# Reordering the first layer's token, norm and weight work in a fused attention and feed-forward kernel

### Which function is being tuned?

```python
x = x + cosine_attention(layernorm(x), ctx)     # the change is here
x = x + quantised_ffn(layernorm(x))             # global max |.| over all tokens, weights in 4-bit blocks
x = x + attention(layernorm(x), ctx)            # 8 heads
x = x + mixture_of_experts(layernorm(x))        # 8 experts, top 2

def cosine_attention(visual, text):             # both of the same batch
    v = visual @ Wv.T + bv                      # 64 wide
    t = text @ Wt.T + bt
    dots = v @ t.T
    return dots / max(|v| |t|, 1e-8)

def lpbq_dequant(w):                            # blocks of 32
    s = max(max|block| / 7, 1e-12)
    return clip(round(w / s), -8, 7) * s
```

### What was edited?

The first deviations are taken by ScalarE's square root and VectorE's reciprocal in place of GpSimd's power. VectorE normalises the first half before it takes the statistics of the second. TensorE turns the first half, then runs 5 warm-up calls (15 instead of 18 stand ahead of it), then makes the text product, the visual product of the first half, and the turn of the second half; the sums of squares follow. ScalarE's order follows TensorE's; the copies of the weight integers go behind all norm products. VectorE makes the weight integers behind both cosines, and GpSimd multiplies by the weight scales behind both additions. The semaphores of the norms become one for each of the three steps, and the third sum of squares has another bank of PSUM.

```diff
-        NSQ_BANKS = (1, 2, 4)
+        NSQ_BANKS = (1, 2, 3)
...
-        WARM = {"first loads": 18, "second layer norm": (4, 4), "token integers": 7, "up scale": 6,
+        WARM = {"first loads": 15, "first tokens": 5, "second layer norm": (4, 4), "token integers": 7, "up scale": 6,
...
-            def rstd_pow(k):
-
-                b = slice(k * HB, (k + 1) * HB)
-                pool.wait_ge(var_ready, k + 1)
-                g.tensor_tensor(out=rstd[:, b], in0=mv[:, b, 1], in1=minus_half[:, b], op=ALU.pow).then_inc(rstd_ready, 1)
-
...
-            rstd_pow(0)
-            rstd_pow(1)
...
             add_cosines(0)
-            back_to_scale(0)
             add_cosines(1)
-            back_to_scale(1)
-            back_to_scale(2)
+            for w in range(3):
+                back_to_scale(w)
...
-            pe.wait_ge(ld["small0"], 16)
-            pe.wait_ge(ld["ctxT"], 16)
-            for h in range(2):
-                mm(ps[rows_of(h), 0, :], s0("WtT", C), text[:, :, h, :], start=True, stop=True).then_inc(t_ps, 1)
-
...
             turn_tokens(0)
+            keep_clock_up(7, WARM["first tokens"])
+            pe.wait_ge(ld["small0"], 16)
+            pe.wait_ge(ld["ctxT"], 16)
+            for h in range(2):
+                mm(ps[rows_of(h), 0, :], s0("WtT", C), text[:, :, h, :], start=True, stop=True).then_inc(t_ps, 1)
+            visual(0)
+            turn_tokens(1)
             pe.wait_ge(halves_ready, 1)
             pe.wait_ge(tsq_ready, 1)
             squared_norms(tsq, range(HB), 0)
-            visual(0)
-            turn_tokens(1)
+            visual(1)
             pe.wait_ge(vsq_ready, 1)
             squared_norms(vsq, range(0, 2), 1)
             text_rows(0)
-            visual(1)
-            pe.wait_ge(t_ready, 1)
-            pe.wait_ge(norm_ready, 1)
-            dot_products(0)
+            text_rows(1)
             pe.wait_ge(vsq_ready, 2)
             squared_norms(vsq, range(2, 4), 2)
-            text_rows(1)
-            pe.wait_ge(norm_ready, 2)
+            pe.wait_ge(t_ready, 1)
+            dot_products(0)
+            pe.wait_ge(norm_ready[2], 1)
             dot_products(1)
...
-            act.wait_ge(ld["small0"], 16)
-            act.wait_ge(t_ps, 2)
-            af(tsq[:, :], ps[:, 0, :], ACT.Square, bias=s0("bt", P)).then_inc(tsq_ready, 1)
...
+            deviations(0, 1)
             take_tokens(0)
+            deviations(1, 2)
+            act.wait_ge(ld["small0"], 16)
+            act.wait_ge(t_ps, 2)
+            af(tsq[:, :], ps[:, 0, :], ACT.Square, bias=s0("bt", P)).then_inc(tsq_ready, 1)
+            square_visual(0)
+            take_tokens(1)
             af(tT[:, :], ps[:, 0, :], ACT.Identity, bias=s0("bt", P)).then_inc(t_ready, 1)
             norms(0)
-            square_visual(0)
-            take_tokens(1)
+            square_visual(1)
             norms(1)
-            norm_products(0, 2)
-            square_visual(1)
-            norm_products(2, HB)
-            weights_back(0)
+            norm_products(0, HB)
             norms(2)
-            weights_back(1)
             norm_products(HB, NB)
-            weights_back(2)
+            for w in range(3):
+                weights_back(w)
             act.wait_ge(ld["ctxT"], 16)
             af(ctxT_hi[0:C, :], ctxT[:, :], ACT.Copy).then_inc(ctxT_hi_ready, 1)
-            deviations(0)
+            deviations(0, 3)
...
-            for h in range(2):
+            def first_stats(h):
                 dve.wait_ge(ld[f"x{h}"], 16)
                 for b in range(h * HB, (h + 1) * HB):
                     i = token_stats(b)
                 link(i)
                 norm_stats(h * HB, (h + 1) * HB)
-            for b in range(NB):
-                if b % HB == 0:
-                    dve.wait_ge(rstd_ready, b // HB + 1)
-                normalise(b).then_inc(xn_ready, 1)
+
+            def reciprocal_deviations(h, n):
+                dve.wait_ge(std_ready, n)
+                link(v.reciprocal(rstd[:, h * HB:(h + 1) * HB], std[:, h * HB:(h + 1) * HB]))
+
+            for h in range(2):
+                first_stats(h)
+                reciprocal_deviations(h, h + 1)
+                for b in range(h * HB, (h + 1) * HB):
+                    normalise(b).then_inc(xn_ready, 1)
...
-            for w in range(2):
-                link(weight_maxima(w))
-                weight_scales(w)
+            link(weight_maxima(0))
+            take_visual(0)
+            weight_scales(0)
+            link(weight_maxima(1))
             reciprocal_norms(0)
-            take_visual(0)
-            n = mark(weight_maxima(2))
+            weight_scales(1)
             reciprocal_norms(1)
-            dve.wait_ge(dve_done, n)
+            link(weight_maxima(2))
+            take_visual(1)
             weight_scales(2)
-            weight_integers(0)
-            take_visual(1)
-            weight_integers(1)
+            reciprocal_norms(2)
...
             cosines(0)
-            reciprocal_norms(2)
-            weight_integers(2)
             cosines(1)
+            for w in range(3):
+                weight_integers(w)
             second_stats(0)
             second_stats(1)
```

More of the change, by code:

```diff
@@ L132, in xattn_ffn_two_layers @@
         dve_done, halves_ready = sem("dve_done"), sem("halves_ready")
-        var_ready, rstd_ready, xn_ready = sem("var_ready"), sem("rstd_ready"), sem("xn_ready")
+        var_ready, xn_ready = sem("var_ready"), sem("xn_ready")
         t_ps, tsq_ready, t_ready = sem("t_ps"), sem("tsq_ready"), sem("t_ready")
-        nsq_ps, norm_ready, rn_ready, cos_ready = sem("nsq_ps"), sem("norm_ready"), sem("rn_ready"), sem("cos_ready")
+        nsq_ps, norm_ready, rn_ready = ([sem(f"{name}_{k}") for k in range(3)] for name in ("nsq_ps", "norm_ready", "rn_ready"))
+        cos_ready = sem("cos_ready")
         cos_added = sem("cos_added")
@@ L340, in squared_norms @@
                     i = mm(ps[:, NSQ_BANKS[n], k * P:(k + 1) * P], sq[:, k * P:(k + 1) * P], halves[:, :], start=True, stop=True)
-                i.then_inc(nsq_ps, 1)
+                i.then_inc(nsq_ps[n], 1)
             def visual(g):
@@ L351, in text_rows @@
             def text_rows(g):
-                pe.wait_ge(rn_ready, 1)
+                pe.wait_ge(rn_ready[0], 1)
                 for j in range(HB):
@@ L376, in _ @@
             text_rows(0)
-            visual(1)
-            pe.wait_ge(t_ready, 1)
-            pe.wait_ge(norm_ready, 1)
-            dot_products(0)
+            text_rows(1)
             pe.wait_ge(vsq_ready, 2)
             squared_norms(vsq, range(2, 4), 2)
-            text_rows(1)
-            pe.wait_ge(norm_ready, 2)
+            pe.wait_ge(t_ready, 1)
+            dot_products(0)
+            pe.wait_ge(norm_ready[2], 1)
             dot_products(1)
             pe.wait_ge(ld["watt"], 16)
-            pe.wait_ge(norm_ready, 3)
             for f in range(2):
@@ L661, in norms @@
             def norms(k):
-                act.wait_ge(nsq_ps, k + 1)
+                act.wait_ge(nsq_ps[k], 1)
                 out = norm_place(norm, k).rearrange("p (g h j) -> p g h j", g=2, h=2) if k == 0 else (
                     norm_place(norm, k).rearrange("p (h j) -> p h j", h=2))
-                af(out, norms_of(k), ACT.Sqrt, bias=nsq_min[:, 0:1]).then_inc(norm_ready, 1)
+                af(out, norms_of(k), ACT.Sqrt, bias=nsq_min[:, 0:1]).then_inc(norm_ready[k], 1)
             def weights_back(w):
@@ L674, in norm_products @@
                 act.wait_ge(rt_ps, g + 1)
-                act.wait_ge(rn_ready, 2 + g)
+                act.wait_ge(rn_ready[1 + g], 1)
                 for b in range(b0, b1):
@@ L678, in norm_products, with deviations @@
                        ).then_inc(cosr_ready, 1)
-            def deviations(g):
-                act.wait_ge(var_ready, 3 + g)
+            def deviations(g, n):
+                act.wait_ge(var_ready, n)
                 af(std[:, g * HB:(g + 1) * HB], mv[:, g * HB:(g + 1) * HB, 1], ACT.Sqrt).then_inc(std_ready, 1)
@@ L709, in _ @@
                    ).then_inc(AB_ready, 1)
-            deviations(1)
+            deviations(1, 4)
             take_values(0)
@@ L904, in _ @@
                 norm_stats(h * HB, (h + 1) * HB)
-            for b in range(NB):
-                if b % HB == 0:
-                    dve.wait_ge(rstd_ready, b // HB + 1)
-                normalise(b).then_inc(xn_ready, 1)
+            def reciprocal_deviations(h, n):
[6 more added lines that the diff above has]
+                    normalise(b).then_inc(xn_ready, 1)
             def reciprocal_norms(k):
-                dve.wait_ge(norm_ready, k + 1)
-                v.reciprocal(norm_place(rn, k), norm_place(norm, k)).then_inc(rn_ready, 1)
+                dve.wait_ge(norm_ready[k], 1)
+                v.reciprocal(norm_place(rn, k), norm_place(norm, k)).then_inc(rn_ready[k], 1)
             def take_visual(g):
@@ L989, in block_max @@
```

(3 more changed lines are left out.)

### Where does the old version spend its time?

The page is one execution under the profiler, slowest core; times in us unless marked ns, Lnnn a source line. Parts: engine busy times, 40 slices in busy tenths (PEclk is TensorE's granted clock), DMA queues, the critical chain, the costliest instruction groups (busy, mean ns, idle before and its releaser), DMA issues.

```text
span 110.2 us, 1884 instructions; the slowest of 8 cores (109.2 to 110.2 us)
## 1 busy us (share of the span) xinstructions
PE 101.9 (93%) x678; PEld 87.4 (79%) x678; DVE 81.2 (74%) x225; ACT 70.1 (64%) x146; POOL 22.1 (20%) x36
## 2 busy tenths in 40 slices
PE   5998999979999998999889899999999997999991
PEld 5994769878687997998777667677787795999990
DVE  5859786898999999898419849958766774483342
ACT  5004789486887999897157389684463916775740
POOL 7033009903498700000116100000000000200000
DMA  2999999999700000000000000000000000000000
GB/s 56 210 272 345 297 306 325 336 345 335 271 37 6 3 0 0 0 0 6 0 0 0 3 0 0 0 0 6 0 0 0 0 0 0 0 6 0 0 0 24
DMA packets 1704, 8.78 MB, mean 80 GB/s; under 512 B 192, under 2 KB 576, under 8 KB 1312
## 3 DMA queue, kind: packets, MB, share of 16 engines
q1 hardware_dynamic: 1552, 8.61, 25.2%
q10 hardware_dynamic: 144, 0.07, 0.3%
HBM read 8.61 MB, written 0.07 MB: 79 GB/s over the span
## 4 chain that ended last, share of the span: by engine, by line
PE 53%; DVE 31%; ACT 5%; issue 5%; POOL 4%; DVEq 0%; ACTq 0%; POOLq 0%
PE ps L316 9%; DVE amax L1034 7%; PE ps L617 7%; PE ps L625 6%; DVE max_cols L1122 4%; PE ps L524 3%; PE ps L525 3%; PE ps L526 3%; PE ps L533 3%; POOL xs L271 3%; PE ps L535 3%; PE ps L534 3%; DVE act L1055 2%; DVE act L1082 2%; DVE sq L1049 2%
## 5 line engine op out<-in xcount | busy, mean ns | idle before, releaser
L316 PE MATMUL ps<-ones 128*128 128x128 f32 x220 | 29.3, 294 | 1.3 <-POOL minus_half L243 1.3
L316 PEld LDWEIGHTS ps<-ones 128*128 128x128 f32 x220 | 28.4, 210 | 1.4 <-POOL minus_half L243 1.3
L839 ACT ACTIVATE E<-ps 128x512 f32<-128x512 f32 x16 | 9.7, 606 | 7.3 <-PE ps L526 6.6
L1131 DVE TENSOR_TENSOR P_lo<-E,P_hi 128x512 fp32r<-128x512 f32 x16 | 10.9, 689 | 4.1 <-ACT P_hi L841 3.9
L855 ACT ACTIVATE hid<-ps,small 128x128 f32<-128x128 f32 x32 | 9.1, 371 | 4.4 <-PE ps L617 4.4
L1122 DVE TENSOR_REDUCE max_cols<-ps 128x1 fp32r<-128x1024 f32 x8 | 9.4, 1216 | 2.8 <-PE ps L490 2.8
L617 PE MATMUL ps<-x4T,w 128*128 128x128 f32 x64 | 8.6, 278 | 0.4 <-DVE x4T L1181 0.4
L625 PE MATMUL ps<-w,hid 128*128 128x128 f32 x64 | 8.3, 275 | 0.0
L617 PEld LDWEIGHTS ps<-x4T,w 128*128 128x128 f32 x64 | 7.8, 192 | 0.6 <-DVE x4T L1181 0.6
L1034 DVE TENSOR_REDUCE amax<-ps 128x1 f32<-128x512 f32 x12 | 7.9, 687 | 0.0
L625 PEld LDWEIGHTS ps<-w,hid 128*128 128x128 f32 x64 | 7.7, 192 | 0.0
(11 more groups left out here) (211 smaller groups left out, 219.2 us busy)
## 6 DMA issues: line engine op xcount, KB each, us to landing
w<-w_dram SPq DMA_DIRECT2D x2, 2048.0 KB, 22.5
watt<-watt_dram SPq DMA_DIRECT2D x1, 1792.0 KB, 13.0
wf<-wf_dram SPq DMA_DIRECT2D x1, 576.0 KB, 7.9
xs<-x_dram SPq DMA_DIRECT2D x2, 256.0 KB, 4.7
b<-b_dram SPq DMA_DIRECT2D x1, 512.0 KB, 25.5
ctxT<-ctxT_dram SPq DMA_DIRECT2D x1, 384.0 KB, 6.7
ctx<-ctx_dram SPq DMA_DIRECT2D x1, 384.0 KB, 14.4
small<-small_dram SPq DMA_DIRECT2D x1, 88.0 KB, 13.5
```

Of the source, the lines that this page charges most:

```text
L316: mm(ps[:, bank, 0:P], ones[:, :], ones[:, :], start=True, stop=True)
L839: i = af(E[:, t, :], o, ACT.Exp, scale=SM_SCALE)
L1131: v.tensor_tensor(P_lo[:, t, :], E[:, t, :], P_hi[:, t, :].bitcast(fp32), ALU.subtract).then_inc(lo_dve, 1)
```

### What were the times without the change?

| | us |
|---|---|
| median of 3 runs | 112.11 |
| lowest, highest of them | 111.92, 121.61 |
| the profiled execution's own time | 111.99 |
| its span (slowest of 8 cores) | 110.2 |
| spans of the 8 cores | 109.2 to 110.2 |

### What happened to the run time?

The edit cost 2.4% of the run time.

The changed kernel takes 114.87 us (median of 8 runs, 114.75 to 115.01) against 112.19 us for the kernel before: ratio 1.0241, 95% interval 1.0217 to 1.0264. It is 2.7 us slower.

The account below looks back on a forecast made before the run. It took the last statistics ahead of the second layer norm as the bound: cosines at about 18.2 plus 4.2 us of VectorE work end near 22.4, 0.7 us late, counted as 0.6. Forecast 112.7 us, 111.7 to 113.6 (8 in 10).

Parts of the forecast that it names:

- the sum: VectorE from the second cosines on, busy without a gap: 3 x 0.55 + 2 x (0.89 + 0.40) = 4.2 us.
- the end of the last statistics ahead of the second layer norm: First layer's end on VectorE: what it gains or loses should reach the kernel's end nearly in full; 21.72 us before.
- The way to the cosines: First layer, up to the second cosines' end: later text product, no weight work between cosines; 18.75 to about 18.2 us.
- the start of the text product: TensorE, first layer: warm-up calls and four transposes ahead of it move its start from 8.5 to some 9.3 us.
- the weight integers had lain in gaps: VectorE in the kernel before: it waits for GpSimd's second cosine addition, and the weight integers lie in gaps.
- three integers at 0.55 us each: VectorE, between the second cosines and both sets of statistics: all three weight integers, 0.55 us each.
- near 22.4: End of the last statistics: cosines at about 18.2 plus 4.2 us, 0.7 us late, counted as 0.6 us.
- 2.58: Both sets of statistics on VectorE after the integers, reckoned as 2 x (0.89 + 0.40) us.
- The strongest way to the other side: First layer: text product starts at 8.4 us as before, second cosines end at 17.2, time 111.8 us; no separate chance given.

### Why was the prediction wrong?

The prediction was 112.7 us, with a range of 111.7 to 113.6, and 0.91 for a time within 2%. The direction was right, and the place too: it said that the end of the last statistics ahead of the second layer norm sets the time, and that the three weight integers, now in front of them, would make VectorE late. The size was wrong, by one term of the sum, and by one loss for which the sum had no term.

**The way to the cosines came out near, on the cautious side.** The prediction moved the start of the text product from 8.5 to 9.3 us; it is 9.21. (The terms that it names, four more warm-up passes at 0.2 us and 0.5 us of transposes, make 9.8; what it took off for a faster later pace was a judgement, and the ten later passes did take 0.13 us each, the first thirty 0.22.) It carried the end of the second cosines from 18.75 to 18.2; it is 17.68. Neither the weight part nor the rest does this alone. The second cosines start at 17.17 to 18.06 us on the eight cores of the kernel before and at 16.49 to 17.00 in the changed kernel; with the weight part undone they start at 17.41 to 17.91, with the weight part alone at 17.13 to 17.60. The prediction also said that the weight integers had lain in gaps, while its own rows show one of them, 0.55 us, in the chain ahead of the first cosines.

**The step that failed: three integers at 0.55 us each.** That price was read where GpSimd stood idle or was the one to wait. In their new place the integers run beside GpSimd's second addition of cosines and its products with the weight scales, and take 566, 1620 and 1179 ns: 3.13 us in the chain instead of 1.65. With GpSimd's additions and scale products cut to a sixteenth of their columns, and VectorE's program unchanged, they took 543 to 608 ns each, the statistics ended at 21.47 us instead of 23.22, and the kernel took 112.37 us against 112.85 for the kernel before (ratio 0.9977, interval 0.9941 to 1.0014). So the main cause of the loss is that VectorE's integers and GpSimd's additions and scale products hold each other up. With the integers at 0.55 us the chain is 17.68 + 1.65 + 2.41 for the two sets of statistics with their gaps = 21.7, the end of before: the rest of the change would have paid for the move.

The Trainium skill says in "SBUF — State Buffer", section "Who interferes with whom", that a VectorE instruction with two inputs in SBUF contends with a GpSimd instruction that reads SBUF, and that the one that issues first has the shared port for its whole instruction while the other blocks. The trace agrees: the integers read the weights and the reciprocal scales from SBUF, the additions and scale products read two SBUF operands as well, and the records of the changed kernel end in turn. GpSimd's first addition ends about as the first integer begins, and takes 1.27 us; the first integer takes 0.57. The second addition, begun during that integer, takes 1.53 us, the second integer, begun during that addition, 1.62, the first scale product, begun during that integer, 1.15 (0.83 in the kernel before), and the third integer, begun during that product, 1.18. That each waits for the whole instruction ahead is inferred from these lengths; no record shows the wait itself.

The same meeting was there in the kernel before, and hidden. Its third integer started at 16.70 and took 0.53 us, and GpSimd's first addition started at 16.78 and took 1.58 us, where its second took 1.26:

```profile
16.70 0.53 DVE L933 TENSOR_TENSOR wf_i<-wf,wf_rs 128x384 int16<-128x384 f32 x1
16.78 1.58 POOL L271 TENSOR_TENSOR xs<-xs,cosr 128x512 f32<-128x512 f32 x1 [7.45 <-DVE cosr L953]
...
19.11 1.26 POOL L271 TENSOR_TENSOR xs<-xs,cosr 128x512 f32<-128x512 f32 x1
```

There GpSimd was the one held up, and VectorE had idle time behind the integer.

**What was not foreseen: the pause costs TensorE its clock.** The sum put nothing down for it. While VectorE is late, TensorE waits 1.8 us for the normalised tokens, where it waited 0.6 before, and has already waited up to 1.0 us for GpSimd just ahead of it. In the profiled execution the granted clock then fell from 1.00 to 0.50 (2.4 to 1.2 GHz) on two of the eight cores, and there the turn of the tokens took 1.12 us instead of 0.66. In each of ten executions one to three cores had the same lowered mean clock, 0.985. The cores that kept the clock had spans of 111.1 to 111.8 us, those that lost it 112.9 to 113.2. Which cores it hits changes from run to run, but the time is that of the slowest of 8, so it is paid each time. With six more of TensorE's filler products, of a matrix of ones, in the pause, and VectorE's integers as slow as before, no core lost its clock there and the ratio was 1.0135 (interval 1.0085 to 1.0185) instead of 1.0241: about 1.1% of the 2.4% is the clock. The two ratios come from two sessions, so this split is rough.

The Trainium skill says in "TensorE: Matmul & The Clock Gate", section "What's actually happening", that the clock is gated by how busy TensorE has lately been, with 1.2 GHz as its idle state and 2.4 GHz as its busy one. The rows around the pause agree: full and half are the two values there, with a mixed one only in a stretch that holds the step.

**What each miss weighs.** Of the 2.2 us between the forecast and the time, the statistics make 0.8: they end at 23.22 us, not near 22.4. The integers took 1.5 us more than reckoned; that the cosines came 0.5 us earlier, and that both sets of statistics took 2.41 us and not 2.58, hid a part of it by luck. The clock makes about 1.2 us, an estimate from the ratio with the pause filled.

**The parts of the change, apart.** With the weight part undone (integers, their copies and the scale products back in their old places) the changed kernel took 113.29 us, a ratio of 1.0051. With the weight part alone, the kernel before took 115.97 us, a ratio of 1.0306. The weight part carries the loss; the other parts soften it when it is there, but are no gain by themselves in the form tried.

**The strongest way to the other side** that the prediction named was a text product as early as before, and 111.8 us. The product started at 9.21 us, and even cosines 1.06 us earlier could not pay for integers behind them that took 3.13 us.

### What carries over to other kernels?

When work of VectorE is moved, look at what GpSimd does in the new place: a price read where GpSimd is idle, or is itself the one held up, is not the price beside its products on SBUF. Then ask of each new wait how long TensorE stands still in it, on every core, since with eight cores the one that loses its clock sets the time; a wait that can't be avoided can be filled with products of ones, as it was here. And judge a move of several parts by its parts: here early tokens and moved weight work brought the second cosines forward only together, and the integers that were only to fill in behind them cost nearly twice what was reckoned.

### What did the runs show of the hardware?

The loss of clock came on some cores and not on others in the same execution, with the same program and the same pause: all eight cores waited 1.8 us for the normalised tokens, and two lost the clock. In ten executions it hit one to three of eight cores each time, and cost a core that it hit about 1.5 to 2 us of its span. With GpSimd's products cut short the pauses were 1.1 to 1.5 us, with no wait for GpSimd just ahead, and in ten executions no core showed the loss.
